# A pipelined transformer layer on one core: the next q projection cut up among the context products, and four other moves in the order of work

## The diff under test

On TensorE: the q projection of `b + 1` is issued in its three groups of terms after the second, third and fourth half of the contexts of head groups 0 and 1. The input transposes are issued per bank, the first ahead of transposed scores 3 and without a wait for `y_done`, the second behind them with that wait. The first half of the v projection of `b + 1` is issued ahead of the last context instead of at the head of the next iteration. The put-off down product runs in two blocks. On ScalarE and VectorE, q for heads 8 to 15 is split after the context of `c` is, and the residual add of `outputs(c, 0)` comes ahead of `last_masks(b, 1)`.

```diff
             def values(b, u):
                 until(act, v_ready, b, u + 1)
+                if u == 0 and not (isinstance(b, int) and b == 0):
+                    until(act, ctx_half, b - 1, 8)
...
                 if b is not None:
                     values(b, 0)
                     values(b, 1)
-                if b is not None:
-                    q_hi(b, 1)
                 if c is not None:
                     round_banks(c, cT_ready, mix_bank, cn_h, cTh_done)
                 if b is not None:
+                    q_hi(b, 1)
                     k_hi(b, 1)
...
                     normalise(c)
-                if b is not None:
-                    q_lo(b, 1)
                 if c is not None:
                     rest_of_banks(c, mix_bank, cn_h, cTh_done, cn_l, cTl_done)
                 if b is not None:
+                    q_lo(b, 1)
                     k_lo(b, 1)
...
                     last_masks(b, 0)
-                    last_masks(b, 1)
                     if c is not None:
                         outputs(c, 0)
+                    last_masks(b, 1)
...
+            def split_product(out, pairs, more=(), rows=False, low=None, part=None):
...
+                third = (0, n - KD, n, len(terms))
                 for i, (lhsT, rhs) in enumerate(terms):
+                    if part is not None and not third[part] <= i < third[part + 1]:
+                        continue
...
+            def input_transposes(b, c, ks=range(KD)):
+                if 0 in ks:
+                    until(pe, n1_ready, b, 1)
...
+                    if c is not None:
+                        until(pe, gelu_done, c, NM)
+                if 1 in ks and c is not None:
                     until(pe, y_done, c, 1)
-                transpose_rows(normed, input_bank, nT_ready)
+                transpose_rows(normed, input_bank, nT_ready, ks)
...
             def iteration(b, c, d, ahead):
                 if b is not None:
-                    project_v(b, 0)
                     project_v(b, 1)
...
                 if d is not None:
-                    down(d, 2, 0, b)
+                    for part in range(4):
+                        down(d, 2, part, b)
                 if b is not None:
                     scores(b, 1, c)
-                if d is not None:
-                    for part in range(1, 4):
-                        down(d, 2, part)
-                if b is not None:
                     scores(b, 2, c)
                 if d is not None:
                     down(d, 3, 0)
                 if c is not None:
                     n2_transposes(c)
                 if d is not None:
-                    down(d, 3, 1)
+                    for part in range(1, 4):
+                        down(d, 3, part)
                 if b is not None:
                     scores(b, 3, c)
-                if d is not None:
-                    down(d, 3, 2)
-                    down(d, 3, 3)
...
-                    if ahead and c is not None:
-                        input_transposes(b + 1, c)
+                    early = ahead and c is not None
+                    if early:
+                        input_transposes(b + 1, c, (0,))
                     scores_T(b, 3)
+                    if early:
+                        input_transposes(b + 1, c, (1,))
                     for g in range(2):
                         for half in range(2):
                             context(b, g, half)
                             scores_T(b, 2 * g + 4, (2 * half, 2 * half + 1))
+                            if early and (g, half) != (0, 0):
+                                project_qk(b + 1, 0, 0, 2 * g + half - 1)
                         scores_T(b, 2 * g + 5)
...
                     context(b, 2, 1)
                     if ahead and c is None:
                         input_transposes(b + 1, c)
+                        project_qk(b + 1, 0, 0)
                     if ahead:
-                        project_qk(b + 1, 0, 0)
                         project_qk(b + 1, 0, 1)
+                        project_v(b + 1, 0)
                     context(b, 3, 0)
                     context(b, 3, 1)
```

More of the change, by code:

```diff
@@ L1292, in route_rows @@
                 last.then_inc(route_mm, 1)
-            def split_product(out, pairs, more=(), rows=False, low=None):
+            def split_product(out, pairs, more=(), rows=False, low=None, part=None):
                 high = [(a[0], a[2]) for a in pairs]
@@ L1306, in split_product, with transpose_rows @@
                 return last
-            def transpose_rows(src, banks, ready_sem):
-                for k in range(KD):
+            def transpose_rows(src, banks, ready_sem, ks=range(KD)):
+                for k in ks:
                     for t in range(NT):
@@ L1314, in transpose_rows @@
                     last.then_inc(ready_sem, 1)
[L1316 to L1321, removed]
+            def input_transposes(b, c, ks=range(KD)):
+                if 0 in ks:
+                    until(pe, n1_ready, b, 1)
+                    if isinstance(b, int) and b == 1:
+                        pe.wait_ge(route_dve, 3)
+                    if c is not None:
+                        until(pe, gelu_done, c, NM)
+                if 1 in ks and c is not None:
                     until(pe, y_done, c, 1)
-                transpose_rows(normed, input_bank, nT_ready)
+                transpose_rows(normed, input_bank, nT_ready, ks)
             def context_to_rows(c):
@@ L1332, in context_to_rows, with project_qk @@
                     last.then_inc(ctxq_ready, 1)
-            def project_qk(b, g, i):
-                if g == 0 and i == 0:
+            def project_qk(b, g, i, part=None):
+                if g == 0 and i == 0 and part in (None, 0):
                     until(pe, nTh_done, b, KD)
@@ L1342, in project_qk @@
                 w = slice(D * i + P * g, D * i + P * g + P)
-                split_product(ffn_bank[i][:, :], [
+                last = split_product(ffn_bank[i][:, :], [
                     (wqkv_h[:, k, w], wqkv_l[:, k, w], nT_h[:, k, :], nT_l[:, k, :]) for k in range(KD)
-                ], [(q_bias_rows[:, g, :], all_ones[:, :].unsqueeze(1).broadcast_to([P, NT, P]))] if i == 0 else []
-                ).then_inc(qk_ready, 1)
+                ], [(q_bias_rows[:, g, :], all_ones[:, :].unsqueeze(1).broadcast_to([P, NT, P]))] if i == 0 else [],
+                    part=part)
+                if part in (None, 2):
+                    last.then_inc(qk_ready, 1)
             def context_transposes(c, b):
@@ L1608, in _ @@
             project_qk(0, 0, 1)
+            project_v(0, 0)
             iteration(0, None, None, True)
```

## The program it belongs to

```
x = x + attn_block(layernorm(x))        # x: (32, 512, 256)
x = x + routed_ffn(layernorm(x))        # one of 8 matrices per position

# attn_block(x):
h = layer_norm(x);  q, k, v = h@Wq+bq, h@Wk+bk, h@Wv+bv        # 16 heads of 16
attn = softmax(q k^T / 4 + band_bias)   # keys i-128..i
x = x + (attn @ v) @ Wo + bo
x = x + gelu(layer_norm(x) @ W1 + b1) @ W2 + b2
```

## Baseline

| | |
|---|---|
| median of 3 runs | 2503.66 us (2500.13 to 2504.26) |
| the profiled execution's own time | 2502.99 us |
| its span | 2501.2 us |
| granted TensorE clock, mean | 0.98 |
| PE busy | 2355.5 us (94%) |
| DVE busy | 1684.3 us (67%) |
| POOL busy | 1315.1 us (53%) |
| ACT busy | 1111.8 us (44%) |
| chain that ended last | PE 67%, DVE 14%, issue 10%, ACT 4% |

### Its profile

The page is one execution under the profiler, slowest core; times in us unless marked ns, Lnnn a source line. Parts: engine busy times, 40 slices in busy tenths (PEclk is TensorE's granted clock), DMA queues, the critical chain, the costliest instruction groups (busy, mean ns, idle before and its releaser), DMA issues.

```text
span 2501.2 us, 52776 instructions
## 1 busy us (share of the span) xinstructions
PE 2355.5 (94%) x15748; PEld 1868.4 (75%) x15749; DVE 1684.3 (67%) x4644; ACT 1111.8 (44%) x2072; POOL 1315.1 (53%) x1589
## 2 busy tenths in 40 slices
PE   6799999999999999999999999999999999997998
PEld 5577777777777777777777777777777777776776
DVE  5577777666666777776667667777676667663664
ACT  1244444444444444444444444444444444443654
POOL 2255555555455555555554455555555554452776
PEclk7699999999999999999999999999999999998999
DMA  6134454434444445444434434445544434333552
GB/s 160 17 80 104 102 102 102 95 91 82 87 88 88 88 97 102 102 102 98 98 83 88 88 88 88 90 98 102 102 102 98 96 81 88 88 74 116 190 187 103
DMA packets 149708, 245.99 MB, mean 98 GB/s; under 512 B 35234, under 2 KB 90914, under 8 KB 149666
## 3 DMA queue, kind: packets, MB, share of 16 engines
q1 hardware_dynamic: 136996, 211.93, 39.4%
q0 software_dynamic: 12672, 33.58, 3.8%
HBM read 58.72 MB, written 52.43 MB: 44 GB/s over the span
## 4 chain that ended last, share of the span: by engine, by line
PE 67%; DVE 14%; issue 10%; ACT 4%; DMA 2%; POOL 2%; SPq 1%; DVEq 0%; POOLq 0%; ACTq 0%
PE ffn_bank L1448 14%; PE ffn_bank L1305 14%; PE mix_bank L1483 9%; PE score_bank L1465 8%; PE score_bank L1397 6%; PE mix_bank L1305 4%; DVE row_max L1062 4%; PE score_bank L1305 3%; DVE score_bank L1056 3%; ACT probs L724 3%; PE score_bank L1330 2%; DVE stats L839 2%; DVE cn_l L975 2%; PE ffn_bank L1312 1%; POOL out_rows L664 1%
## 5 line engine op out<-in xcount | busy, mean ns | idle before, releaser
L724 ACT ACTIVATE probs<-score_bank 128x512 f32<-128x512 f32 (+1 forms) x1024 | 468.4, 547 | 237.7 <-PE score_bank L1465 237.7
L608 POOL TENSOR_SCALAR_AFFINE_SELECT probs<-probs 128x768 f32<-128x768 f32 x512 | 477.6, 963 | 136.5 <-ACT probs L724 136.5
L1448 PE MATMUL ffn_bank<-w,hidden 128*128 128x256 f32 x2048 | 492.7, 379 | 0.0
L1056 DVE COPY_PREDICATED score_bank<-wraps,score_bank 128x254 f32<-128x254 uint32 x1024 | 384.4, 421 | 94.7 <-PE score_bank L1397 84.6
L1448 PEld LDWEIGHTS ffn_bank<-w,hidden 128*128 128x128 f32 x2048 | 365.8, 190 | 40.0
L1062 DVE TENSOR_REDUCE row_max<-score_bank 128x2 f32<-128x258 f32 x1024 | 386.7, 420 | 0.0
L1397 PE MATMUL score_bank<-k_stack,q_pad 96*128 96x256 f32 (+1 forms) x2048 | 353.1, 299 | 18.4 <-DVE row_max L1062 10.4
L1397 PEld LDWEIGHTS score_bank<-k_stack,q_pad 96*128 96x128 f32 x2048 | 298.8, 194 | 78.7 <-DVE row_max L1062 37.9
L710 ACT ACTIVATE hidden<-ffn_bank,b_col 128x512 f32<-128x512 f32 x256 | 176.3, 689 | 355.3 <-PE ffn_bank L1305 355.3
L1465 PE MATMUL score_bank<-q_pad,k_stack 98*128 98x512 f32 (+1 forms) x1024 | 310.4, 415 | 12.1 <-ACT probs L724 10.5
L1005 DVE COPY_PREDICATED probs<-wraps,v_ones 128x256 f32<-128x256 uint32 x256 | 136.6, 547 | 268.8 <-ACT probs L724 268.8
(11 more groups left out here) (197 smaller groups left out, 3979.0 us busy)
## 6 DMA issues: line engine op xcount, KB each, us to landing
q_pad<-q_h SPq DMA_DIRECT2D x512, 128.0 KB, 2.4
k_stack<-k_h SPq DMA_DIRECT2D x512, 64.0 KB, 2.0
q_pad<-q_l SPq DMA_DIRECT2D x256, 128.0 KB, 2.4
attended<-shape_constants SPq DMA_DIRECT2D x32, 544.0 KB, 10.8
x_in<-in_L_attn_x SPq DMA_DIRECT2D x32, 512.0 KB, 4.4
k_stack<-k_l SPq DMA_DIRECT2D x256, 64.0 KB, 2.0
hidden<-attended SPq DMA_DIRECT2D x18, 512.0 KB, 4.0
ctxT<-attended SPq DMA_DIRECT2D x8, 512.0 KB, 4.2
```

The source lines that it names most:

```text
L608: done = nc.gpsimd.affine_select(out=part, in_=part, compare_op=ALU.is_ge, fill=0.0, base=0 if sign == 1 else WINDOW - P, pattern=[[0, n], ...
L724: nc.scalar.activation(probs[:, p % 4, 4 * P * kc:4 * P * kc + n], score_bank[kc][:, 0:n], ACT.Exp, scale=SCALE).then_inc(exp_done, 1)
L1056: nc.vector.copy_predicated(keys[:, :, 0:P - 1], wraps[:, 0:P - 1].unsqueeze(1).broadcast_to([P, 2, P - 1]), keys[:, :, P + 1:2 * P]).then ...
L1448: last = mm(bank[:, D * (t % 2):D * (t % 2) + D], hidden[:, m, P * t:P * t + P], w2[:, m, :], start=m == 0, stop=m == NM - 1)
```

## On the chip

Change in run time: -0.39%.

The changed kernel takes 2493.07 us (median of 5, 2489.34 to 2494.45) against 2503.66 us before in the same series: ratio 0.9961, 95% interval 0.9947 to 0.9975. That is 10.6 us less, where 24.7 were forecast.

What follows compares the result with a forecast made beforehand. TensorE bounds the loop, idle about 2 us of a 68.3 us iteration. Gains of 2.7 us less losses of 1.9, with perhaps 0.1 back, net about 0.8 us, 24 us over some 30 iterations: 2479 us, range 2455 to 2501.

Steps and rivals of the forecast that it cites:

- VectorE and GpSimd gain less: Second normalisation's transposes: TensorE gains 0.9 us at cn_l, the other two engines less, costing about 0.4 us.
- The input transposes and the q projection among the contexts: TensorE: the 0.79 us wait for the residual add goes, and 1.0 of q's 1.73 us vanishes among exponential-paced contexts.
- Half of v ahead of the last context: Behind the last context: v's other half waits for that context's copy, a loss of about 1.0 us.
- Context split ahead of q: Rounding the context ahead of q_hi removes TensorE's 0.92 us wait for cn_l.
- The late residual add ahead of the second up product: Down product ends just ahead of head 3; residual add falls about 1 us later, holding second up product about 0.5 us.
- Fewer changes between down and scores may give back 0.1: On TensorE, fewer switches between down product and scores may return 0.1 us against the losses.
- The other side: q pieces delay scores feeding ScalarE: 0.7 us slower per iteration, about 2525 us; slower by over 0.2% has chance 0.10.

Runs made afterwards that it cites:

- attention part alone: Kernel before with q pieces among contexts, two-step input transposes, earlier residual add, first half of v ahead of last context; down product and split order unchanged: 2481.99 us.

## Review

### Why the prediction was wrong: the direction held, the gain was less than half of the forecast

The change was forecast to save 0.8 us in each of some 30 iterations (2479 us). It saves 0.36 us (2493.07 us against 2503.66). Below, "scores 0" is the score product of head 0 for the row maxima (1, 2 and 3 likewise), and an "up product" is one of the pieces of the MLP's first product, which stand between the heads.

**Main cause.** By the lengths of the stretches TensorE won 2.76 us per iteration, where 2.7 were forecast, and lost 2.4, where 1.9 were. What it lost more is for the most part the time in which VectorE was not ready. With the context split ahead of q, TensorE reaches the scores 0.98 us sooner after the start of the output projection. VectorE must finish the output residual and head 0's maximum before TensorE can go on, and it hardly came sooner at all: its residual add starts 2.93 us after the start of the output projection instead of 3.01. So 0.8 us come back as a wait a few microseconds later. With the order of the splits changed alone, the output projection takes 3.13 us instead of 4.11, and the stretch from scores 0 to the first up product 10.26 instead of 9.48. And with one 0.65 us instruction of VectorE (the low part of k) put behind head 0 in the otherwise fully changed kernel, that stretch fell from 10.46 to 9.79 us and the time to 2473.7 us.

The down product in two blocks adds a loss of 0.5 us, as forecast: with it spread over the heads again and all else kept, the changed kernel takes 2478.6 us. The early half of v adds another: with it put back alone, 2477.3 us.

Step by step, per iteration:

- **"VectorE and GpSimd gain less", at a cost of 0.4 us: the step that failed.** The mechanism was named, the size was half of the real one, and the place was wrong. VectorE's residual gained 0.08 us, not the 0.5 that this cost implies. The low part of q had run while TensorE was busy with the k projection; now it runs after the low part of the context and itself waits 0.36 us for ScalarE. Before, VectorE had stood 0.74 us for TensorE ahead of the residual; now TensorE has to wait for VectorE. From scores 0 to the second pair of the first up product the kernel before took 10.13 us, the order alone 10.92, the whole change 10.93: 0.8 us lost, with the down product in blocks or not. The wait stands at scores 1 (0.41 us for the residual) when the down product is spread and at scores 2 (0.53 us for head 0's maximum) when it is in blocks. It was expected at the transposes of the second normalisation, and nothing waits there.
- **The input transposes and the q projection among the contexts: 1.79 us forecast (0.79 of wait, and 1.0 of the 1.73 us of q), 1.57 measured.** q left the stretch behind, and the stretch of transposed scores grew by only 0.16 us. The 1.15 us of idle time to which the forecast pointed contain the 0.79 already counted and the two waits of 0.18 for the exponentials. So 1.15 of the 1.57 us were idle time, and 0.42 came out of time that counted as busy; that this time had been spaced by the exponentials fits, but no run shows it by itself. The Trainium skill ("Perfetto Trace Analysis", section "Optimization Strategy") states that where the most-contended engine changes between regimes, interleaving the regimes may help. The 1.57 us agree with that in effect; by busy time, though, TensorE led ScalarE in this stretch too (16.78 us against 14.98 of 17.93).
- **Half of v ahead of the last context: a loss of 1.0 us forecast, about 0.99 found, in part by luck.** With everything in the attention part changed and nothing else, the contexts of group 2 to the next output projection take 14.59 us, where 15.33 less the 1.73 of q is 13.60. But with v put back in the changed kernel 0.57 us of this loss stay, since the last context then waits for GpSimd's masks (0.37 us shown). That part comes from moving q away and was not forecast. The move of v itself costs 0.43 to 0.45 us: 0.81 are shown as the forecast wait for the copied context, and it hides the wait for the masks.
- **Context split ahead of q: 0.92 us of wait removed, right, and exceeded.** 0.98 us are won in the output projection, and 0.21 in the stretch before it, since the high part of the context comes sooner.
- **The late residual add ahead of the second up product: 0.5 us forecast, 0.51 measured.** From the second pair of the first up product to the second up product it is 1.91 us instead of 1.40, in the changed kernel against the one with the down product spread, and with the blocks alone against the kernel before. The wait shown is 0.36.
- **"Fewer changes between down and scores may give back 0.1": nothing came back.** From scores 0 to the second pair of the first up product it is 10.13 us with and without the blocks in the kernel before, and 10.93 in both forms of the changed one.
- **Not forecast: 0.09 us more between the second up product and the transposed scores,** with the order alone, with the blocks alone and with both. The cause is open.
- **The other side was added up wrongly.** Its own terms (q at its full cost, 0.5 us of disturbed exponentials, 1 us instead of 0.5 for the residual add) make the iteration 1.2 us slower and not 0.7, about 2540 us and not 2525. It did not happen: the pieces of q left no wait for the exponentials.

By parts: attention -0.59 (forecast -0.79), order of the splits -0.31 (forecast -0.52), blocks +0.51 to +0.59 (forecast +0.4). All three missed to the same side, and the net is a small difference of large terms: some 2.8 us won against 2.4 lost.

### What to carry to other kernels

When a wait of the busiest engine is removed, follow the engine that serves it next: write down for both when they reach the next point where they meet, and count as gain only what the later one gains. Here VectorE's residual came 0.08 us sooner after the start of the projection and the projection 0.21 us sooner, 0.29 together; the order of the splits alone gave 0.31. A reordering that serves one engine sooner by delaying work on another can be made whole by moving that other work further back, behind the first result which the busy engine waits for; here one moved instruction was worth 19 us. And try the parts of a combined change singly: here the order of the splits alone gave -12 us, the attention part alone -22 and the blocks alone +17, and the sum hid all three.

### What the runs showed that was not expected

The idle time that the trace shows is less than what a wait costs. The wait of 0.53 us at scores 2 was worth 0.67 us in its stretch when it was removed, and that of 0.36 us at the second up product 0.51.

A group of matmuls right behind the down product takes longer to the next start than elsewhere: about 0.65 us for a group that otherwise takes 0.47, be it scores or an up product. Where such a group stands on one side of a cut in one kernel and on the other side in the next, 0.18 us seem to move. Why it takes longer is not shown.

The start of the kernel differs between kernels and executions by more than some of the parts are worth. In one run (attention part alone) the span up to 139 us ran at a mean granted clock of 0.78, in another (down product spread again) at 0.74, a mix of the clock's two levels of 1.2 and 2.4 GHz, and the first GpSimd normalisation of the loop began at 133.99 us and at 138.95. From 300 to 2100 us both stood at 1.00. The busy time by stage, of the first and of the second:

```profile
0.00:100.00 100.00, 65.12 (x326) 51.46 (x327) 60.95 (x174) 22.29 (x45) 36.09 (x49) 0.75 0.48 106
```

```profile
0.00:100.00 100.00, 68.76 (x326) 54.68 (x327) 56.69 (x155) 22.31 (x45) 35.95 (x49) 0.71 0.47 106
```

So the whole times of these two are 3.4 us apart while their iterations differ by 0.28 us, 8 us over 30; the loop that began 5 us sooner makes the difference. The two are different kernels, and whether their schedule or chance sets the start is not shown. But four executions of one kernel (v put back) lie between 2473.47 and 2482.34 us. For parts as small as these, the length of one iteration tells more than a whole time.
